# First group's bias rows copied from SBUF, later bias rows, patch, reciprocals and fetches in another order

**Profiler page.** One profiled execution on the slowest core, in us unless ns is written; L12 is line 12 of the kernel. 1 busy time (PEld: TensorE's weight loads), 2 busy tenths in 40 slices (PEclk: granted clock), 3 DMA queues, 4 the chain that ended last, 5 costly groups with the idle time before them and its releaser, 6 DMA issues.

```text
span 2485.4 us, 38083 instructions; the slowest of 8 cores (2460.7 to 2485.4 us)
## 1 busy us (share of the span) xinstructions
PE 2362.0 (95%) x11860; PEld 1096.6 (44%) x11860; DVE 1444.5 (58%) x2411; ACT 1318.0 (53%) x1604; POOL 136.7 (5%) x144
## 2 busy tenths in 40 slices
PE   1999998999899999999999998999999999999999
PEld 0444443544444444444444443444444444444444
DVE  3565574555545554555555687576766645556556
ACT  1443434999899998999999941222221111111110
POOL 3000020000000000000000000000000000000000
PEclk8999998999999998999999999999999999999999
DMA  9332414543433423343433326444554574555563
GB/s 179 126 106 97 139 64 121 129 111 95 111 95 90 107 80 82 94 108 95 111 95 94 87 34 102 77 77 79 92 93 77 85 143 71 99 84 80 82 99 92
DMA packets 188386, 241.25 MB, mean 97 GB/s; under 512 B 9666, under 2 KB 141826, under 8 KB 186148
## 3 DMA queue, kind: packets, MB, share of 16 engines
q0 software_dynamic: 64816, 98.94, 23.8%
q1 hardware_dynamic: 123380, 139.87, 20.2%
HBM read 257.42 MB, written 63.50 MB: 129 GB/s over the span
## 4 chain that ended last, share of the span: by engine, by line
PE 78%; DVE 7%; DVEq 6%; DMA 5%; issue 2%; ACT 2%; SPq 1%; ACTq 0%; POOL 0%; POOLq 0%
PE SP L463 54%; PE OA L463 12%; PE OB L463 12%; DVEq L863 2%; DVE edgt L860 2%; DMA big<-e_hbm 1%; DVEq L884 1%; DMA f32s<-wupT 1%; DVE big L992 1%; DMA rp_hbm<-f32s 1%; DMA big<-q_hbm 1%; DMA f32c<-brpad 1%; DVE f32s L765 0%; ACT f32c L1190 0%; DMA k_hbm<-bfc 0%
## 5 line engine op out<-in xcount | busy, mean ns | idle before, releaser
L1234 ACT ACTIVATE bfc<-SP 128x1024 bf16<-128x1024 f32 x1024 | 964.8, 1048 | 88.8 <-PE SP L463 79.2
L463 PE MATMUL SP<-big 66*128 66x512 bf16 (+4 forms) x3008 | 788.7, 356 | 35.1 <-DVEq L794 12.6
L463 PE MATMUL SP<-big,f32s 128*128 128x512 bf16 x2880 | 640.5, 380 | 12.9 <-DVE x_own L1001 5.6
L1190 ACT ACTIVATE f32c<-SP 128x512 f32<-128x512 f32 x256 | 152.5, 597 | 680.9 <-PE SP L463 656.2
L463 PEld LDWEIGHTS SP<-big,f32s 128*128 128x128 bf16 x2880 | 280.9, 98 | 357.1 <-issue 22.4
L463 PEld LDWEIGHTS SP<-big 66*128 66x128 bf16 (+1 forms) x3008 | 274.4, 98 | 370.0 <-issue 148.8
L463 PE MATMUL OB<-bfc,f32s 128*128 128x512 bf16 x1024 | 392.2, 383 | 6.6 <-DVE edgt L883 6.6
L463 PE MATMUL OA<-bfc,f32s 128*128 128x512 bf16 x1024 | 394.0, 385 | 0.3 <-DVE edgt L881 0.2
L992 DVE TENSOR_TENSOR big<-f32c,bfc 128x512 bf16<-128x512 f32 x256 | 175.8, 691 | 252.9 <-ACT f32c L1190 249.5
L765 DVE CAST f32s<-SP 128x257 bf16<-128x257 f32 x256 | 110.0, 430 | 225.0 <-PE SP L463 198.0
L1001 DVE TENSOR_TENSOR x_own<-x_own,SP 128x512 f32<-128x512 f32 x288 | 194.2, 686 | 71.8 <-PE SP L463 70.1
(11 more groups left out here) (151 smaller groups left out, 1726.0 us busy)
## 6 DMA issues: line engine op xcount, KB each, us to landing
f32s<-wupT POOLq DMA_DIRECT2D x36, 1024.0 KB, 12.8
rp_hbm<-f32s SPq DMA_DIRECT2D x32, 1024.0 KB, 4.6
big<-rp_hbm SPq DMA_DIRECT2D x32, 768.0 KB, 5.3
big<-wdnT POOLq DMA_DIRECT2D x18, 1024.0 KB, 8.2
f32s<-wdnT POOLq DMA_DIRECT2D x18, 1024.0 KB, 8.3
big<-q_hbm SPq DMA_DIRECT2D x64, 256.0 KB, 6.2
x_own<-xT SPq DMA_DIRECT2D x4, 2048.0 KB, 11.2
big<-xT SPq DMA_DIRECT2D x4, 2048.0 KB, 11.0
```

Of the source, the lines that this page charges most:

```text
L463: return E.matmul(dst, lhsT, rhs, start=start, stop=stop, skip_group_check=True)
L1190: E.activation(dst, UP[u % 2], AF.Gelu).then_inc(s_u, 1)
L1234: E.activation(pch[c % 4], SP[qk_bank[c][0]][:, :], AF.Exp).then_inc(s_exp, 1)
```

**Timings so far.**

| what | value |
|---|---|
| median of 3 runs | 2484.74 us |
| the profiled execution | 2486.89 us; span of its slowest core (core 4) 2485.4 us |
| spans of cores 0 to 7 | 2483.3, 2473.3, 2479.1, 2460.7, 2485.4, 2469.6, 2470.0, 2484.8 us |
| busy, core 4 | PE 95%, DVE 58%, ACT 53%, POOL 5% |
| mean granted TensorE clock | 0.982 to 0.989 |
| attention groups, core 4 | from 399.6 us to about 1410 us |

**Task.**

```python
x = x + attn(layernorm(x))            # x: [4, 4096, 1024], 16 heads of 64
x = x + moe(layernorm(x))             # 2 shared and 16 routed experts, top 4

def attn(x):
    q, k, v = split(x @ Wqkv.T + bqkv)
    offsets = clip(j - i, -128, 128) + 128
    rp  = einsum('bhik,rk->bhir', q, Wr) + br         # relative position, 257 columns
    pos = take_along_axis(rp, offsets)
    return softmax(q @ k.T / 8 + pos) @ v
```

**Change tried.** The first group's bias rows are copied from `ebf` to the query operand inside SBUF, by four transfers, with no wait for the store to HBM; the store comes behind them. The bias rows of blocks 2 and 3 are made behind the second group's position casts and the first patch. In each group the patch stands between the two reciprocals. The loads of keys and values start six steps later in a group, those of the second chunk at the third group's start instead of the second's. The divisions of the last two groups are spread over the routed experts 3 and 4.

```diff
+    def sync_e_first(E):
+        E.wait_ge(v_e, 1)
+        for hh in range(2):
+            for n in range(2):
+                E.dma_start(out=qaug[0][hh][64 + n:65 + n, :].rearrange("p (v q) -> p v q", v=4),
+                            in_=bass.AP(f32s, 0, [[8192, 128], [1, 8192]]).bitcast(BF16)[
+                                hh:64:16, 8192 + n * 2048:8704 + n * 2048]
+                            ).then_inc(d_er[0], 16)
...
                 if s_i == 7 and tc == 2:
+                    sync_e_first(E)
                     sync_e_store(E, 0)
-                    sync_e_rows(E, 0)
...
-            E.wait_ge(t_pv, max(4 * (ch - 1), 1) * NKC)
+            E.wait_ge(t_pv, 2 * NKC if ch == 1 else 4 * (ch - 1) * NKC + 6)
             gpsimd_k_load(E, ch)
             gpsimd_v_load(E, ch, 0, 32, d_v[ch % 2])
...
-        vector_bias_rows(E, 2)
-        vector_bias_rows(E, 3)
         for g in range(NG - 2):
             vector_rp(E, g + 1)
             if g == 0:
                 vector_patch(E, 0)
+                vector_bias_rows(E, 2)
+                vector_bias_rows(E, 3)
             vector_edges(E, g + 1)
             vector_out(E, g)
-            vector_finish(E, g, [0, 1])
+            vector_finish(E, g, [0])
             vector_patch(E, g + 1)
-            vector_finish(E, g, [2, 3])
+            vector_finish(E, g, [1, 2, 3])
...
-                    if th == 0 and e == 3 and i % 2:
-                        vector_finish(E, NG - 2, [i // 2])
+                    if th == 0 and e in (3, 4) and i in (1, 4, 6, 7):
+                        vector_finish(E, NG + e - 5, [(1, 4, 6, 7).index(i)])
...
-                if th == 0 and e == 2:
-                    vector_finish(E, NG - 1)
```

More of the change, by code:

```diff
@@ L673, in tensor_program @@
                 E.wait_ge(d_q[g % 2], 32 * (g // 2 + 1))
-                E.wait_ge(d_er[g % 2], 32 * (g // 2 + 1))
+                E.wait_ge(d_er[g % 2], 32 * (g // 2 + 1) + (0 if g % 2 else 32))
                 if qblk == 0:
@@ L689, in tensor_program @@
                             E.wait_ge(d_q[gr % 2], 32 * (gr // 2 + 1))
-                            E.wait_ge(d_er[gr % 2], 32 * (gr // 2 + 1))
+                            E.wait_ge(d_er[gr % 2], 32 * (gr // 2 + 1) + (0 if gr % 2 else 32))
                         tensor_rp(E, gr, jr)
```

**Predicted.** TensorE was taken to bound the kernel, standing still for VectorE or fetches, with half clock after stops of 3 us or more. Terms of 9, 8, 13, 10 and 3 us sum to 43 us off: 2441 us, between 2430 and 2455.

**After the run.** The edit saved 1.1% of the run time.

| | before | after |
|---|---|---|
| median | 2484.55 us | 2457.92 us |
| ratio, 95% interval | | 0.9888 (0.9872 to 0.9904) |
| span of the slowest core in the profiled execution | 2485.4 us (core 4) | 2455.4 us (core 0) |
| range of the cores' spans | 2460.7 to 2485.4 us | 2434.3 to 2455.4 us |

What follows compares the result with a forecast made beforehand.

Steps and rivals of the forecast that it cites:

- Second group's casts: Before the second group's position casts: TensorE's 4.79 us stop behind 5.3 us of bias rows goes, 9 us with its slow stretch.
- Loads of keys and values: Key and value loads end core 4's waits for query and bias rows, 16 us; 13 net, one load meeting a fetch.
- Patch between the reciprocals: Seven patch waits of 1.8 us vanish, patch 3.35 us earlier; casts behind the division about 0.7 us late; net 8 us.
- First group's rows by copy: First group: three transfers fewer in series, wait falling from 3.0 to about 1.3 us; 3 us, clock partly included.
- Divisions among the experts: Among the experts: VectorE's unbroken work from 1524.43 to 1548.01 us; divisions spread over two experts fit, 10 us.

**Why the prediction was wrong.**

The direction was right, the size was not: the prediction said 43 us, the kernel lost 26.6 us. What it gained comes mainly from the first groups of the seven later chunks, in which the patch and the starts of the loads were moved: they took 220 us instead of 250 on the slowest cores. With all loads put back to their old starts and the rest of the change kept, the kernel took 2476.1 us instead of 2457.9, 18.2 us more. That number holds two things: the stops for rows and tiles that the old loads caused in the later chunks (9 us in the mean of the cores, 16 on core 0), and a collision that the moved bias rows would have made, since the second group's position tile is now stored later and would have met the second chunk's load (its group took 43.4 us in the mean instead of 31.4). What it did not gain hangs on two stops. One that was to vanish stayed, for a reason that the prediction had not seen, and one new stop was priced far too low. With both taken away the kernel took 2447.1 us.

**Second group's casts, 9 us predicted: the step that failed.** The prediction took the stop of 4.79 us to be the price of 5.3 us of bias rows, and let it vanish with them. It overlooked a second condition on the same casts: they write the one tile from which the first group's position rows are being stored, and must wait for that store. In the trace after, VectorE sits idle for 4.2 to 5.0 us there and TensorE for 3.5 to 4.2 us, with a slow stretch still behind it (a granted clock of 0.83 in the 10 us around it on core 0). Putting the bias rows back made the first group 46.3 us long in the mean of the cores, against 44.5 to 45.8 us in three executions with them moved: 0.5 to 1.8 us, and not 9, is this term. The trace of the kernel before shows the second condition already. On core 4 the first group's position rows are stored at 414.58 us, and the fetch that must wait for that store goes out at 419.58 us, so the store had landed only 0.8 us before the first cast:

```profile
414.58 0.37 SPq L281 DMA_DIRECT2D rp_hbm<-f32s  x1
419.58 0.37 SPq L285 DMA_DIRECT2D big<-rp_hbm  x1
420.42 0.43 DVE L765 CAST f32s<-SP 128x257 bf16<-128x257 f32 x1 [0.26 <-issue]
```

With a tile of their own for the second group's casts the first group took 39.2 us, 5.4 us less than in the changed kernel and 7.2 less than before the change; most of the predicted 9 us was there, behind the store.

**Loads of keys and values, 13 us predicted net.** The gain was about right, its price undersized. In the first groups of the seven later chunks, each with a patch and six with the start of a load, the slowest cores went from 250 to 220 us, 30 us where 24 had been counted as 16 for the collisions and 8 for the patch. Before the change three of these groups on core 4 held a wait for a transfer and were together 19 us longer than the same groups without one, about 2 us of it for a patch stop just ahead; so the collisions were worth some 17 us there, and the rest of the 30 is the patch's. (Core 3, which the prediction took as free of such waits, had one of 1.1 us for query rows.) But the second chunk's load now goes out together with the fetch of the fourth group's bias rows (475.33 against 475.10 us on core 0), with 1 MB of x in the same two microseconds; the rows took 16 us to land. Four of the eight cores stopped for 4.8 to 6.5 us, and their third group took 37.5 to 41.7 us, where it had taken 30.5 to 32.2 us before the change. Three us had been set aside for this; on the slowest core it cost 11. With that one load issued six steps later the stops of this size went away on all cores, and the third group's mean fell from 35.4 to 31.5 us.

**Patch between the reciprocals, 8 us predicted.** Right in kind, undersized: with the loads in their old places and the patch in its new one, the seven groups take 229.4 us in the mean instead of 243.3, 14 us less. The 8 us for the waits themselves held: a group with the patch stop and nothing more took 32.5 to 32.8 us before, and these groups took 31.3 to 31.7 us on nearly every core after, about 1.1 us less in each of the seven. What had been put at nothing is the clock, since the prediction let it fall only behind stops of 3 us or more. In the kernel before, 47 of the 56 such groups on the eight cores had no wait of TensorE for a transfer of more than 0.3 us, and in 29 of these the clock went to half right behind the patch stop of 1.8 to 1.9 us: such a group took 34.1 to 34.5 or 35.7 to 35.8 us, in all some 8 us for each core in the mean. In the changed kernel the clock stayed full in all 56. Core 3 before has both cases, behind a stop of 1.90 us that ended at 541.36 us and behind one of 1.86 us that ended at 668.27 us:

```profile
542.00:545.00 3.00, 3.00 (x15) 1.74 (x14) 1.12 (x2) 1.24 (x2) 0.00 (x0) 0.52 1.02 202
669.00:672.00 3.00, 3.00 (x27) 2.04 (x26) 1.59 (x4) 2.58 (x3) 0.00 (x0) 1.00 1.01 203
```

**First group's rows by copy, 3 us predicted.** The stop before the first matmul was 2.4 to 3.9 us, depending on the core, and is now 1.79 us on every core; 1.3 us had been expected. What ends it now is not the copy but the last addition of the value bias. The clock was not saved: 0.51 in the 10 us behind it on core 0.

**Divisions among the experts, 10 us predicted.** The stretch behind attention became 7.6 us shorter; that the divisions' new place did it is read from the trace, no run puts it back. VectorE still runs for some 14 us without a break in each of the two experts that carry a division, and TensorE is busy 8.4 of 10 us there instead of 9.95, 1.6 us lost twice. The stage table of core 0 after, around the first of them:

```profile
1500.00:1510.00 10.00, 9.95 (x48) 4.51 (x47) 6.85 (x7) 3.58 (x6) 0.88 (x1) 1.00 0.75 133
1510.00:1520.00 10.00, 8.37 (x39) 3.71 (x39) 9.48 (x12) 1.79 (x3) 0.00 (x0) 1.00 0.08 7
1520.00:1530.00 10.00, 9.95 (x47) 4.54 (x47) 8.40 (x14) 0.00 (x0) 0.00 (x0) 1.00 0.23 25
```

**The sum, and why the two misses weigh in full.** By the slowest cores' spans, 2485.4 to 2455.4 us: 2.9 us up to the first group's copy, 19.5 us in the rest of attention, 7.6 us behind it. The prediction had 12, 21 and 10: what was missing is nearly all in the first group, while in the rest of attention the undersized gain and the undersized price almost cancel, which is luck. (The medians differ by 26.6 us, the slowest cores' spans by 30.) The metric is the slowest of eight cores, so one stop that is left on any of them holds the time. A tile of their own for the second group's casts alone gave 2454.9 us and the second chunk's load six steps later alone 2459.2 us, neither apart from 2457.9 by more than its uncertainty; both together gave 2447.1 us, with an interval of the ratio that does not meet the changed kernel's. That is 40 us below the kernel before on the same chip (2487.1 us) and 6 us above the predicted 2441.

**What to carry to other kernels.**

When work is moved from in front of an instruction, list every wait of that instruction and find the time at which each would be met without the moved work; here the next one, the store out of the only buffer, was met about 1 us earlier than the old one, and the gain was that, not the whole stop. A load that is moved away from a fetch must be placed against all fetches of its new place; the one moved load that was not shifted behind them cost the slowest core 11 us. When stops are taken away, look at the clock behind each of them in the trace and not only behind the long ones; here that was about half of what the moved patch gave. With a time that is the slowest core's, look for the stop that each core keeps, since taking away one of two shows nothing until the other is gone.

**What the runs showed of the hardware.**

A stop's length alone does not tell whether the clock falls. The stop of 1.79 us before the first group is followed by a granted clock of 0.51 for 10 us on core 0 after, that is nearly all at 1.2 GHz. Behind the patch stops of 1.8 to 1.9 us within attention, in the kernel before, it fell to half in 29 of the 47 groups that had no wait for a transfer, and stayed full in the other 18; on core 3 a stop of 1.90 us was followed by 0.52 and one of 1.86 us by 1.00. What decides between them no run here shows. Behind a stop the even rhythm of the attention matmuls of 512 columns is 0.43 us instead of 0.22 (core 4 before: starts at 404.19 and 404.62 us, later at 412.14 and 412.36 us). The Trainium skill ("TensorE: Matmul & The Clock Gate", section "Wait — 56ns, not 53.3ns?") gives 426.7 and 215.7 ns from start to start at 512 columns; the trace agrees.

The transfers that one core issued together all became slow, not only the last. In the third group of core 0 the position tile's fetch took 8.5 us (median of the run 5.0), the query rows 12.0 (6.1), the load of x 19.8, values 19.0. The Trainium skill ("DMA: Bandwidth & Descriptors", section "Queues, rings and completion order") says that each DMA engine takes packets in turn from the queues that have work; here the small bias rows, 8 KB each, took 16 us beside the 2 MB of the load, which fits it.

In the profile of the changed kernel the even cores stopped and the odd ones hardly did; each odd core issued the same load 6 to 9 us earlier than its partner (at 467 to 471 us against 474 to 477). In this execution and two further ones, one core of every pair of neighbours was 9 to 21 us longer than the other, the even one in nine of twelve cases. The Trainium skill ("HBM Reference", section "Specifications (TRN2)") says that the two cores of a memory domain share its bandwidth. No run here takes the partner core's traffic away, so whether this makes the later core of each pair the one that stops was not shown.
